# One-core attention and routed feed-forward layer: the overflow sums of both attention tests moved, the ones product and the weighting set two heads apart, the function tables loaded by small activations of their own

## The chip, the core and the metric

The kernel runs on one core of a Trainium2 chip, as one program. The metric is the device time of one execution in microseconds. PE is TensorE (PEld its weight loads), DVE is VectorE, ACT is ScalarE, POOL is GpSimd, SP is SyncE, which here only issues transfers; L793 is line 793 of the kernel before.

## The reference

One layer on x (512 tokens by 512 columns) with three residual steps, each behind a layer norm:

```python
x = x + cross_attention(layernorm(x), ctx)       # 16 heads of 32, 8192 keys, softmax, biases
x = x + self_attention(layernorm(x))             # 16 heads of 32, 512 keys, causal, ALiBi bias
x = x + feed_forward(layernorm(x))               # 8 experts of hidden size 2048, each token by one
```

The cross attention clips its scores at 10,000 and replaces everything by the mean where a softmax gives a NaN. The kernel computes both softmaxes without subtracting a maximum, adds up what would show an overflow, and has a general path (general_cross, general_self) which runs only when that test fails. With the inputs used here it does not run.

## The kernel before

The program is a row of blocks; each block has one hand-written, in-order instruction queue for each engine, the queues wait for each other on semaphores, and a block begins when every engine has finished the block before. Three blocks touch the change.

**The output block (test_and_output, L797 to L893).** The loop of the cross attention leaves a numerator `oacc` and partial denominators `dacc`, in G = 4 groups of four heads. PE adds the denominators over the partitions with a product with ones (L848). For each group DVE takes a reciprocal (L876) and multiplies (L878, the division), ACT adds the bias of v (L887, `o_ready`), and PE multiplies by Wo (L856), four matmuls for a group, so that all four output tiles are complete only after the fourth group. DVE adds the residual (L882). SP loads meanwhile Wo, x, the four weights of the self attention and, last in its queue, the biases of the experts (L835, `bias_in`). ACT waits for these after its four groups, splits them (L891), POOL makes the low halves (L869) and SP stores them (L839). Then ACT calls `sums` four times (L789): three activations over 128x512 with an accumulated output, of the denominators, of their reciprocals and of the numerators times zero.

**The self attention (self_attention, L948 to L1219).** DVE and ACT make the layer norm (L63 to L78, with a square root on ACT, L71). PE transposes the result (L86), ACT keeps the high halves (L1193, `xh_kept`), DVE the low ones (L1139, `xl_kept`); POOL makes the low halves of the three weights (L1032, `wl_done`). PE projects q and k of groups 0 and 1, then v, then groups 2 and 3 (L1050, L1064), twelve matmuls for each of q and k of a group: high by high, low by high, high by low weights. ACT and DVE split q and k, and SP and POOL stack them by DMA (L1000, L1009); q and k of groups 2 and 3 are stacked by SP while the first heads run, and `scores(8)` is the first to need them.

Then the score stage. `scores(h)` (L1079, L1081) fills one of two sets of three PSUM banks; ACT takes the exponentials (L1215) of head h into one of two buffers, each for the four heads of a group. After `scores(4g + 6)`, PE computes for group g the ones product into bank 7 and, right behind it, the weighting into bank 6 (both L1091). DVE takes the reciprocal of bank 7 (L1161) and multiplies (L1164, `o_kept`). The order of PE, and the order of ACT:

```python
for h in range(H):
    if h + 2 < H: scores(h + 2)
    if h and h % HG == 0: weighted(h // HG - 1)   # ones product, then weighting
```

```python
    act.activation(pr[...], ps[...], ACT.Exp)     # head h
    if h % HG == 2 and h > HG: test(h // HG - 1)  # three sums
```

So ACT makes the sums of group g between the exponentials of heads 4g + 6 and 4g + 7. Exponentials of head 8 and later wait for the weighting whose buffer they take over. After the last group PE multiplies by the output weights (L1123: four groups, four tiles), DVE adds the residual and takes the moments of the next layer norm (L1172, L63), and a few small instructions compare all sums with their limits (L1178 to L1182).

**The router block (in feed_forward, L1645 to L1809).** SP issues 4 MB of expert weights, then eight small constants (`loaded`), then stores. ACT and DVE make the layer norm, PE transposes and computes the gate logits (L1674) once the constants are in. A chain of small DVE instructions follows.

## Time and profile before

| what | value |
|---|---|
| median of 3 runs | 1258.57 us (1258.38 to 1261.2) |
| the profiled execution's own time | 1259.11 us, span 1257.5 us |
| loop of the cross attention and what is ahead of it | 0 to 828.2 us |
| output block | 828.2 to 858.8 us |
| self attention | 858.8 to 979.8 us |
| router block | 979.8 to 1022.9 us |
| loop over the tiles of the experts | 1022.9 to 1257.5 us |

All times in the rows are microseconds from the start of the span. A row of a timeline merges like instructions; "idle before" in brackets is how long the engine stood idle ahead of it, and behind the arrow stands what ended this. PEclk is the TensorE clock granted in a stretch, 1.00 for 2.4 GHz and 0.50 for 1.2 GHz.

### The profile page before, as it was taken

Reading aid. Unit: us, or ns where it says so; the run is one execution under the profiler, and the core shown is the slowest. Engines: PE = TensorE matmul, PEld = TensorE weight load, DVE = VectorE, ACT = ScalarE, POOL = GpSimd, SP = SyncE. Lnnn points to the kernel's source line nnn. Section 1 sums busy time; section 2 is a strip of 40 time slices with the busy share of each in tenths; the row PEclk is TensorE's granted clock in tenths of the full one; section 3 lists DMA queues with packets and bytes.
Section 4 is the critical chain, followed back from the end, with each engine's and each line's share of the span. In section 5 each row is a group of like instructions: output and inputs, shape, how many; then the busy total and the mean of one; then the engine's idle time right before and its main releaser. Section 6 shows DMA issues by size and latency. Waiting matters only on the chain. (4 is left out here: it accounts for less than half of the span.)

```text
span 1257.5 us, 17162 instructions
## 1 busy us (share of the span) xinstructions
PE 1138.7 (91%) x5961; PEld 712.0 (57%) x5961; DVE 976.9 (78%) x689; ACT 823.3 (65%) x932; POOL 183.9 (15%) x169
## 2 busy tenths in 40 slices
PE   5699999999999999999999999875978329999997
PEld 3355555555555555555555555324853318887776
DVE  4488988989888898889889888985223356888887
ACT  3177777777777777777777777725342216777776
POOL 2010100101101101111101100015100011343233
PEclk9899999999999999999999999997988559999999
DMA  7844344343343442443433434164620747899982
GB/s 224 192 118 121 83 111 104 92 123 93 99 125 80 112 123 70 124 110 82 125 97 95 115 78 101 34 212 77 150 52 1 289 173 244 351 358 343 346 334 86
DMA packets 73064, 183.83 MB, mean 146 GB/s; under 512 B 13851, under 2 KB 14875, under 8 KB 64238
## 3 DMA queue, kind: packets, MB, share of 16 engines
q1 hardware_dynamic: 69232, 172.77, 46.2%
q0 software_dynamic: 3792, 10.55, 3.2%
q8 instruction: 22, 0.36, 0.1%
q14 instruction: 18, 0.15, 0.0%
HBM read 101.32 MB, written 5.41 MB: 85 GB/s over the span
## 5 line engine op out<-in xcount | busy, mean ns | idle before, releaser
L520 DVE TENSOR_TENSOR den_acc<-den_acc,probs 128x2048 f32<-128x2048 f32 x192 | 456.0, 2375 | 96.5 <-ACT probs L399 89.8
L399 ACT ACTIVATE probs<-psum 128x1024 f32<-128x1024 f32 x384 | 382.2, 1027 | 191.2 <-PE psum L301 179.5
L301 PE MATMUL psum<-wide,k_stack 128*128 128x512 f32 x1024 | 338.8, 414 | 17.1 <-DMA wide<-qh 10.6
L301 PEld LDWEIGHTS psum<-wide,k_stack 128*128 128x128 f32 x1024 | 173.2, 190 | 177.0 <-issue 105.6
L338 PE MATMUL psum<-probs,v 128*32 128x512 f32 x1536 | 191.1, 600 | 0.0
L170 POOL TENSOR_TENSOR ctx_l<-ctx_raw,ctx_h 128x512 fp32r<-128x512 f32 x48 | 80.4, 1678 | 631.1 <-ACT ctx_h L403 631.1
L1606 DVE TENSOR_TENSOR wsplit_l<-w,wsplit_h 128x2048 fp32r<-128x2048 f32 x68 | 154.6, 2286 | 8.4 <-ACT wsplit_h L1602 7.8
L520 DVE TENSOR_TENSOR den_acc<-den_acc,x 128x2048 f32<-128x2048 f32 x64 | 153.0, 2390 | 0.1
L1602 ACT CAST wsplit_h<-w 128x2048 fp32r<-128x2048 f32 x68 | 129.8, 1912 | 16.7 <-PE psum L1923 16.7
L399 ACT ACTIVATE x<-psum 128x1024 f32<-128x1024 f32 x128 | 126.2, 1025 | 0.2 <-PE psum L301 0.2
L284 PE MATMUL psum<-wv_h,ctx_h 128*128 128x512 f32 x192 | 77.0, 401 | 12.7 <-DVE wv_l L480 12.5
L338 PEld LDWEIGHTS psum<-probs,v 128*32 128x32 f32 x1536 | 36.9, 109 | 84.8 <-issue 84.5
L284 PE MATMUL psum<-wv_l,ctx_h 128*128 128x512 f32 x192 | 76.6, 399 | 0.0
L284 PE MATMUL psum<-wv_h,ctx_l 128*128 128x512 f32 x192 | 76.4, 398 | 0.0
L287 PE MATMUL psum<-ctx_h,wk_h 128*128 128x512 f32 x192 | 75.8, 395 | 0.0
L287 PE MATMUL psum<-ctx_h,wk_l 128*128 128x512 f32 x192 | 75.5, 393 | 0.0
L287 PE MATMUL psum<-ctx_l,wk_h 128*128 128x512 f32 x192 | 75.0, 391 | 0.0
L338 PE MATMUL psum<-x,v 128*32 128x512 f32 x512 | 66.6, 592 | 0.0
L388 ACT ACTIVATE k_split<-psum,cols 128x512 fp32r<-128x512 f32 x64 | 43.9, 687 | 18.2 <-PE psum L287 18.2
L1923 PE MATMUL psum<-wsplit_l,xg_h 128*128 128x512 f32 x132 | 53.0, 402 | 0.0
L1923 PE MATMUL psum<-wsplit_h,xg_h 128*128 128x512 f32 x132 | 53.0, 402 | 0.0
L1923 PE MATMUL psum<-wsplit_h,xg_l 128*128 128x512 f32 x132 | 52.9, 401 | 0.0
(229 smaller groups left out, 1407.1 us busy)
## 6 DMA issues: line engine op xcount, KB each, us to landing
w<-in_w SPq DMA_DIRECT2D x68, 1024.0 KB, 6.5
k_stack<-k_split SPq DMA_DIRECT2D x512, 128.0 KB, 2.7
ctx_raw<-in_ctxT SPq DMA_DIRECT2D x16, 768.0 KB, 4.8
wide<-qh SPq DMA_DIRECT2D x8, 256.0 KB, 6.2
q_stack_s<-qh_s SPq DMA_DIRECT2D x8, 256.0 KB, 4.0
x_in<-in_x SPq DMA_DIRECT2D x1, 1024.0 KB, 10.7
wq<-in_Wq SPq DMA_DIRECT2D x1, 1024.0 KB, 11.5
wide<-ql SPq DMA_DIRECT2D x4, 256.0 KB, 5.6
```

Of the source, the lines that this page charges most:

```text
L170: pool.tensor_tensor(cl[par][:, k, :], craw[:, k, :], ch[par][:, k, :].bitcast(F32), ALU.subtract).then_inc(cl_done, 1)
L284: last = pe.matmul(bank(ps, 6), c[:, k, cols], w[:, k, :], start=(m == 0), stop=(m == 8))
L287: last = pe.matmul(bank(ps, 7), w[:, k, cols], c[:, k, :], start=(m == 0), stop=(m == 8))
L301: last = pe.matmul(sbank(j), ks[:, g, j, c * P:c * P + P], qs[:, j, g, :], start=True, stop=True)
L338: last = pe.matmul(ps[D * j:D * j + D, (4 + g % 2) * 512:(5 + g % 2) * 512], vb[par][:, c, hd:hd + D], pr[i % RING][:, j, :], start=(c == ...
L388: act.activation(khl[g % 2][:, 0, :], bank(ps, 7), ACT.Identity, bias=s.bk[:, g:g + 1]).then_inc(kh_kept, 1)
L399: act.activation(pr[i % RING][:, 2 * pair:2 * pair + 2, :], ps[:, pair * 1024:pair * 1024 + 1024], ACT.Exp).then_inc((ea_done, eb_done)[pa ...
L520: dve.tensor_tensor(dacc[:, g, :, :], dacc[:, g, :, :], pr[i % RING][:, :, :], ALU.add).then_inc(den_added, 1)
L1602: act.copy(wh[i % HC][:, :, :], raw[i][:, :, :]).then_inc(wh_done, 1)
L1606: dve.tensor_tensor(wl[i % HC][:, :, :], raw[i][:, :, :], wh[i % HC][:, :, :].bitcast(F32), ALU.subtract).then_inc(wl_done, 1)
L1923: mm = pe.matmul(out, x[a][:, xcols, :], w[b], start=False, stop=(last and m == 2))
```

## The change

- Of the three sums of a group, ACT keeps two. The third, over the numerators, becomes an accumulated output of the division: the multiplication on DVE is now a tensor_tensor_reduce (`divide`). The comparison takes one small instruction more, since this slot is now multiplied by zero before it is compared.
- In the output block ACT makes the two sums of a group right behind that group's `o_ready`, and the split of the biases, with its wait for their load, is moved from behind the fourth group to behind the third.
- In the self attention PE starts the first projection when the first bank has been read, and waits for all low halves only ahead of the first product that uses them.
- `weighted` is split: the ones product keeps its place, the weighting comes two heads later (after `scores(4g + 8)`). The sums of a group come one head later on ACT, behind head 4g + 7.
- The square root of the layer norm goes ahead of the first weight copy on ACT. A one-column exponential behind the third weight copy, and a one-column square root ahead of the last group's sums, bring in the function tables.

```diff
--- before.py
+++ after.py
@@ -784,14 +784,20 @@
         general_heads(s, d, kT_d, v_d, even, oacc)
 
 
-def sums(act, s, layer, g, junk, den, rden, o, junk_free):
+def sums(act, s, layer, g, junk, den, rden, junk_free):
 
     at = (layer * G + g) * 3
-    for i, (src, scale) in enumerate(((den, 1.0), (rden, 1.0), (o, 0.0))):
-        if 3 * g + i:
-            act.wait_ge(junk_free, 3 * g + i)
-        act.activation(junk[:, :], src, ACT.Copy, scale=scale, accum_out=s.sums[:, at + i:at + i + 1])\
-           .then_inc(junk_free, 1)
+    for i, src in enumerate((den, rden)):
+        if 2 * g + i:
+            act.wait_ge(junk_free, 2 * g + i)
+        act.activation(junk[:, :], src, ACT.Copy, accum_out=s.sums[:, at + i:at + i + 1]).then_inc(junk_free, 1)
+
+
+def divide(dve, s, layer, g, out, o, rden):
+
+    at = (layer * G + g) * 3 + 2
+    return dve.tensor_tensor_reduce(out=out, in0=o, in1=rden, scale=1.0, scalar=0.0, op0=ALU.mult, op1=ALU.add,
+                                    accum_out=s.sums[:, at:at + 1])
 
 
 def test_and_output(s, d, oacc, dacc, x_out):
@@ -875,22 +881,23 @@
                     dve.wait_ge(den_made, g + 1)
                     dve.reciprocal(rden[:, g, :], bank(ps, g)).then_inc(rec_done, 1)
                     dve.wait_ge(rec_done, g + 1)
-                    dve.tensor_tensor(on[:, g, :], oacc[:, g, :], rden[:, g, :], ALU.mult).then_inc(div_done, 1)
+                    divide(dve, s, 0, g, on[:, g, :], oacc[:, g, :], rden[:, g, :]).then_inc(div_done, 1)
                 for t in range(NT):
                     dve.wait_ge(y_made, t + 1)
                     dve.wait_ge(out_sum, t + 1)
                     dve.tensor_tensor(x_out[:, t, :], x[:, t, :], bank(ps, 4 + t), ALU.add)
+
             @block.scalar
             def _(act):
                 for g in range(G):
                     act.wait_ge(div_done, g + 1)
                     act.activation(on[:, g, :], on[:, g, :], ACT.Identity, bias=s.bv[:, g:g + 1])\
                        .then_inc(o_ready, 1)
-                act.wait_ge(bias_in, 32)
-                for i in range(2):
-                    act.copy(bh[i][:, :], braw[i][:, :]).then_inc(bias_high, 1)
-                for g in range(G):
-                    sums(act, s, 0, g, junk, bank(ps, g), rden[:, g, :], oacc[:, g, :], junk_free)
+                    sums(act, s, 0, g, junk, bank(ps, g), rden[:, g, :], junk_free)
+                    if g == G - 2:
+                        act.wait_ge(bias_in, 32)
+                        for i in range(2):
+                            act.copy(bh[i][:, :], braw[i][:, :]).then_inc(bias_high, 1)
 
 
 def cross_output(s, d, oacc, x_out):
...
@@ -1036,7 +1043,6 @@
             @block.tensor
             def _(pe):
                 s.ln.tensor_turn(pe, 1, xn)
-                pe.wait_ge(xl_kept, NC)
 
                 parts = ((0, 0), (0, 1), (1, 0))
 
@@ -1046,7 +1052,13 @@
                         for a, b in parts:
                             if g == 0 and a == 1:
                                 pe.wait_ge(wl_done, i + 1)
+                            if g == 0 and b == 1:
+                                pe.wait_ge(xl_kept, NC)
                             for k in range(NC):
+                                if g == 0 and i == 0 and n < NC:
+                                    pe.wait_ge(xh_kept, k + 1)
+                                    if k == 0:
+                                        pe.wait_ge(xl_kept, 1)
                                 last = pe.matmul(bank(ps, 2 * g + i), (wh, wl)[a][i][:, k, g * P:g * P + P],
                                                  xnT[b][:, k, :], start=(n == 0), stop=(n == 3 * NC - 1))
                                 n += 1
@@ -1093,13 +1105,18 @@
                                              tile_position=(0, D * j), skip_group_check=True)
                     return last
 
-                def weighted(g):
+                def denominators(g):
 
                     pe.wait_ge(e_done, g * HG + HG)
                     if g:
+                        pe.wait_ge(r_done, g)
+                        pe.wait_ge(junk_free, 2 * g - 1)
+                    over_keys(g, 7, lambda c, h: s.ones[:, 0:D]).then_inc(den_made, 1)
+
+                def weighted(g):
+
+                    if g:
                         pe.wait_ge(o_kept, g)
-                        pe.wait_ge(junk_free, 3 * g - 2)
-                    over_keys(g, 7, lambda c, h: s.ones[:, 0:D]).then_inc(den_made, 1)
                     over_keys(g, 6, lambda c, h: v[:, c, h * D:h * D + D]).then_inc(o_made, 1)
 
                 pe.wait_ge(alibi_in, 64)
@@ -1114,7 +1131,10 @@
                     if h + 2 < H:
                         scores(h + 2)
                     if h and h % HG == 0:
+                        denominators(h // HG - 1)
+                    if h > HG and h % HG == 2:
                         weighted(h // HG - 1)
+                denominators(G - 1)
                 weighted(G - 1)
 
                 for g in range(G):
@@ -1157,11 +1177,11 @@
 
                     dve.wait_ge(den_made, g + 1)
                     if g >= 2:
-                        dve.wait_ge(junk_free, 3 * (g - 2) + 2)
+                        dve.wait_ge(junk_free, 2 * g - 2)
                     dve.reciprocal(rden[g % 2][:, :], bank(ps, 7)).then_inc(r_done, 1)
                     dve.wait_ge(r_done, g + 1)
                     dve.wait_ge(o_made, g + 1)
-                    dve.tensor_tensor(oT[:, g, :], bank(ps, 6), rden[g % 2][:, :], ALU.mult).then_inc(o_kept, 1)
+                    divide(dve, s, 1, g, oT[:, g, :], bank(ps, 6), rden[g % 2][:, :]).then_inc(o_kept, 1)
 
                 dve.wait_ge(causal_in, 16)
                 for g in range(G - 1):
@@ -1174,9 +1194,12 @@
                     dve.wait_ge(x_done, t + 1)
                     s.ln.vector_moments(dve, 2, x_out, t)
                     if t == 0:
-                        dve.wait_ge(junk_free, 3 * G)
-                        dve.tensor_tensor(fine[:, :], s.sums[:, :], limit[:, :], ALU.is_le).then_inc(fine_done, 1)
+                        dve.wait_ge(junk_free, 2 * G)
+                        dve.wait_ge(o_kept, G)
+                        dve.tensor_tensor(fine[:, :], s.sums[:, :], limit[:, 0, :], ALU.mult).then_inc(fine_done, 1)
                         dve.wait_ge(fine_done, 1)
+                        dve.tensor_tensor(fine[:, :], fine[:, :], limit[:, 1, :], ALU.is_le).then_inc(fine_done, 1)
+                        dve.wait_ge(fine_done, 2)
                         dve.tensor_reduce(okm[:, :], fine[:, :], AX.X, ALU.min).then_inc(min_done, 1)
                 dve.wait_ge(sum_made, 1)
                 dve.tensor_scalar(bad[:, :], ps[:, 4 * 512:4 * 512 + 1], float(P), None, ALU.is_lt)
@@ -1185,13 +1208,14 @@
             def _(act):
 
                 act.wait_ge(s.w_loaded, 64)
+                s.ln.scalar_roots(act, 1)
                 act.copy(wh[0][:, :, :], w[0][:, :, :]).then_inc(wh_done, 1)
-                s.ln.scalar_roots(act, 1)
                 act.copy(wh[1][:, :, :], w[1][:, :, :]).then_inc(wh_done, 1)
                 for k in range(NC):
                     act.wait_ge(s.ln.turned, NC + k + 1)
                     act.copy(xnT[0][:, k, :], bank(ps, k)).then_inc(xh_kept, 1)
                 act.copy(wh[2][:, :, :], w[2][:, :, :]).then_inc(wh_done, 1)
+                act.activation(junk[:, 0:1], s.eps[:, :], ACT.Exp)
                 for g in range(2):
                     act.wait_ge(proj, 2 * g + 2)
                     act.copy(khl[:, 0, g, :], bank(ps, 2 * g + 1)).then_inc(k_step, 1)
@@ -1205,8 +1229,7 @@
                 def test(g):
 
                     act.wait_ge(r_done, g + 1)
-                    act.wait_ge(o_kept, g + 1)
-                    sums(act, s, 1, g, junk, bank(ps, 7), rden[g % 2][:, :], oT[:, g, :], junk_free)
+                    sums(act, s, 1, g, junk, bank(ps, 7), rden[g % 2][:, :], junk_free)
 
                 for h in range(H):
                     act.wait_ge(s_made, h + 1)
@@ -1214,8 +1237,9 @@
                         act.wait_ge(o_made, h // HG - 1)
                     act.activation(pr[h // HG % 2][:, h % HG, :], ps[:, 1536 * (h % 2):1536 * (h % 2) + TOT], ACT.Exp)\
                        .then_inc(e_done, 1)
-                    if h % HG == 2 and h > HG:
+                    if h % HG == 3 and h > HG:
                         test(h // HG - 1)
+                act.activation(s.ln.std[:, 0:1], s.eps[:, :], ACT.Sqrt)
                 test(G - 1)
 
 
@@ -2122,7 +2146,7 @@
         both = np.concatenate([top, low, np.zeros((26, H, T), np.float32)])
         arrays[name] = np.ascontiguousarray(both.reshape(32, G, HG, T).transpose(0, 2, 1, 3))
     arrays["causal"] = np.ascontiguousarray((np.tril(np.full((P, P), -1e30, np.float32), -1)))
-    arrays["limit"] = np.array([[1e20, 1e6, 0.0]] * G + [[1e37, 1e25, 0.0]] * G, np.float32).reshape(-1)
+    arrays["limit"] = np.array([[[1, 1, 0]] * (2 * G), [[1e20, 1e6, 0]] * G + [[1e37, 1e25, 0]] * G], np.float32).reshape(2, -1)
 
     dist = np.arange(P)[:, None] + (T - P) - np.arange(T)[None, :]
     arrays["strip"] = np.where(dist >= 0, -dist, NEG).astype(np.float32)
```

## Rows read from the trace of the kernel before

**Rows 1.** Timeline of ACT in the output block.
```profile
846.40 0.72 ACT L887 ACTIVATE o_divided<-o_divided,cols 128x512 f32<-128x512 f32 x1 [3.27 <-DVE o_divided L878]
849.29 0.42 ACT L891 CAST bias_h<-bias 128x128 fp32r<-128x128 f32 x2 [2.17 <-DMA bias<-in_b]
...
858.30 0.19 ACT L793 ACTIVATION_READ_ACCUMULATOR junk<-o_acc 128x1 f32 x1
```

**Rows 2.** Timeline of PE and of DVE in the output block.
```profile
847.18 3.70 PE L856 MATMUL psum<-wo_t,o_divided 128*128 128x512 f32 x8 [0.29 <-ACT o_divided L887]
...
850.91 0.69 DVE L882 TENSOR_TENSOR x<-x_t,psum 128x512 f32<-128x512 f32 x1 [0.17 <-PE psum L856]
```

**Rows 3.** Timeline of the first 18 us of the self attention, all engines.
```profile
860.68 1.28 ACT L71 ACT_TABLE_LOAD   x1
861.18 0.36 DVE L66 BATCH_NORM_AGGREGATE ln_mv<-ln_stats 128x2 f32<-128x6 f32 x4
...
866.82 1.29 DVE L1139 TENSOR_TENSOR xnT_l<-psum,xnT_h 128x512 fp32r<-128x512 f32 x2 [2.38 <-ACT xnT_h L1193]
...
869.36 1.61 PE L1050 MATMUL psum<-xnT_h,wq_high 128*128 128x512 f32 x4 [2.62 <-DVE xnT_l L1139]
...
873.55 4.60 POOL L1032 TENSOR_TENSOR wv_low<-wv_s,wv_high 128x2048 fp32r<-128x2048 f32 x1
...
875.65 1.07 PE L1050 MATMUL psum<-xnT_h,wk_low 128*128 128x512 f32 x4
```

**Rows 4.** Timeline of ACT in the score stage.
```profile
904.56 1.28 ACT L1215 ACT_TABLE_LOAD   x1
905.85 2.37 ACT L1215 ACTIVATE probs_s<-psum 128x1280 f32<-128x1280 f32 x2
...
920.38 0.60 ACT L793 ACTIVATE junk_s<-psum 128x512 f32<-128x512 f32 x1 [5.34 <-DVE oT L1164]
...
922.48 2.34 ACT L1215 ACTIVATE probs_s<-psum 128x1280 f32<-128x1280 f32 x2
```

**Rows 5.** Timeline of PE in the score stage.
```profile
909.83 0.51 PE L1079 MATMUL psum<-q_stack_s,k_stack_s 128*128 128x512 f32 x1 [0.24 <-ACT probs_s L1215]
...
910.97 0.49 PE L1079 MATMUL psum<-q_stack_s,k_stack_s 128*128 128x512 f32 x1
...
913.69 2.36 PE L1091 MATMUL psum<-probs_s,ones 128*32 128x512 f32 x32
...
915.87 2.34 PE L1091 MATMUL psum<-probs_s,v_s 128*32 128x512 f32 x32
...
920.75 0.47 PE L1079 MATMUL psum<-q_stack_s,k_stack_s 128*128 128x512 f32 x1 [1.31 <-issue]
...
954.23 4.49 PE L1091 MATMUL psum<-probs_s,ones 128*32 128x512 f32 x32 [4.23 <-ACT probs_s L1215]
...
960.86 14.00 PE L1123 MATMUL psum<-wo_s,oT 128*128 128x512 f32 x32
```

**Rows 6.** SP's timeline, and its transfers with KB and us to landing.
```profile
909.55 7.19 SPq L1009 DMA_DIRECT2D k_stack_s<-khl_s  x8
...
k_stack_s<-khl_s SPq DMA_DIRECT2D x4, 256.0 KB, 3.9
```

**Rows 7.** Timeline of DVE, first group's reciprocal and the comparison.
```profile
916.20 3.36 DVE L1161 RECIPROCAL rden_s<-psum 128x512 f32<-128x512 f32 x1 [10.93 <-PE psum L1091]
...
973.87 0.15 DVE L1178 TENSOR_TENSOR fine<-sums_tested,limit 128x24 f32<-128x24 f32 x1
```

**Rows 8.** Timeline of ACT and of PE at the head of the router block.
```profile
982.20 1.28 ACT L71 ACT_TABLE_LOAD   x1 [17.06 <-issue]
...
998.63 7.00 PE L1674 MATMUL psum<-gate_w,xnT 128*128 128x8 f32 x32 [10.31 <-DMA iotaT<-in_iota]
```

**Rows 9.** Windows: us, busy time of each engine, PEclk, DMA share, GB/s.
```profile
924.70:931.00 6.30, 6.30 (x36) 3.58 (x39) 0.00 (x0) 2.60 (x3) 0.00 (x0) 0.50 0.00 0
...
949.90:954.20 4.30, 0.10 (x1) 0.00 (x0) 0.84 (x2) 3.25 (x7) 0.00 (x0) 0.73 0.00 0
```

More of the change, by code:

```diff
@@ L979, in self_attention @@
         causal, same = sb("causal", [P, P], F32R), sb("same", [P, P], F32R)
-        okm, fine, limit = sb("ok_min", [P, 1]), sb("fine", [P, 6 * G]), sb("limit", [P, 6 * G])
+        okm, fine, limit = sb("ok_min", [P, 1]), sb("fine", [P, 6 * G]), sb("limit", [P, 2, 6 * G])
         (wh_done, wl_done, xh_kept, xl_kept, proj, q_step, k_step, ql_done, kl_done, v_kept, alibi_in, causal_in) = \
@@ L1017, in _ @@
             def _(sp):
-                sp.dma_start(limit[:, :], d["limit"].partition_broadcast(P)).then_inc(causal_in, 16)
+                sp.dma_start(limit[:, :, :], d["limit"].partition_broadcast(P)).then_inc(causal_in, 16)
                 stack_q(sp, 0)
```

## The prediction

> **What bounds the kernel now.** I read first the windows by stage, then the timeline of each engine in the three blocks that the change touches, then the windows of short stretches for the clock. The loop of the cross attention and the loop over the expert tiles are left as they are; all that can move is 152 us, from 828.2 on. There no engine is busy throughout: each block is a chain of waits.
>
> In the output block the sums come last. ACT has the fourth group's bias added from 846.40, then waits for the experts' biases until 849.29, and from there its row of sums runs until 858.49 [rows 1], while PE ends at 850.88 and DVE at 851.60 [rows 2]. The next block begins at 858.77.
>
> In the self attention PE's first projection starts at 869.36, when DVE has its low halves [rows 3]. In the score stage a head costs ACT 1.2 us and PE 1.14 us (909.83 to 910.97), a ones product 2.2 us and a weighting 2.3 us at full clock [rows 4, 5]. That is about 9 us of PE for a group, and 7 us of ACT. Yet a group takes 13.5 (from the first ones product at 913.69 to the fourth at 954.23 [rows 5]): ACT, behind head 6, waits 5.34 us for the division before it can make sums, takes 2.1 us for three of them (920.38 to 922.48), and only then has its exponential of head 7 [rows 4], for which PE stands [rows 5, 9]. The chain is ones product, weighting, reciprocal (3.36 us [rows 7]), division, sums, exponential, scores, and nothing of it overlaps. After such stalls PE also runs at half clock: PEclk 0.50 for the 6.3 us after 924.70, and 0.73 on average in the stall at 949.90 [rows 9]; the ones product behind that stall takes from 954.23 to about 958.5 in place of 2.2 us [rows 5].
>
> **The output block.** Eight sums instead of twelve; one costs 0.73 us (849.71 to 858.49 over twelve [rows 1]), so a pair is 1.5 us and fits in the 3.27 us that ACT waits between divisions [rows 1]. All but the last pair leave the end of the block. Against this stands the moved wait: the casts now stand ahead of the fourth group on ACT, and their data come at 849.29 [rows 1]. The transfers are the same and start at the same time, so they still do. Queued behind are the fourth group's bias add, its pair of sums, PE's last four matmuls and DVE's four residual tiles. Casts until 849.7, bias add until 850.4, PE from 850.43 instead of 847.18; DVE ends 4.42 us after PE's start [rows 2], at 854.85; the last sums are done by 852. The block would end 3.6 us earlier.
>
> But PE now stands idle from 846.9 to 850.4, which before it did not (0.29 us [rows 2]). The stall of 4.23 us ahead of 954.23 dropped the clock to 0.50, and a slow stretch lasts 4 to 7 us [rows 5, 9]. The last product is 3.7 us at full clock, 7.3 us if all is at half: then the block gains nothing. Ends: 3.6 and 0 us; I take the middle, as the clock can fall late or rise within the product: **-1.9 us**.
>
> The Trainium skill ("TensorE: Matmul & The Clock Gate", section on HAM oscillation) has the same rule and it speaks against this edit: waits between short bursts of matmuls throttle the array again, and each burst pays anew. Without that rule the sum below would be 1.7 us lower, with it in full 1.9 us higher.
>
> **The division with a sum.** No row shows a tensor_tensor_reduce. Nearest are the plain division, 0.69 us like every DVE pass over 128x512 (850.91 [rows 2]), and the reciprocal, 3.36 us [rows 7]. Its work is that of the multiplication with a running sum, so I take 0.7 to 0.9 us. In the output block the fourth division is then done by 847.2, hidden by the wait until 849.7 up to a price of 1.5 us each; in the score stage the replay below gives the same end up to 1.4 us. Cost 0.
>
> **The start of the self attention.** The table load and root now go first: the load (1.28 us [rows 3]) ends 1.3 us after the block's start, while the moments are ready 2.77 us after it (861.18 plus 0.36), so the root comes at 861.6 instead of 861.98: 0.4 us. The weight copies behind it are later, the second ends at 865.6, just ahead of the first bank to be copied. The Trainium skill ("ScalarE: Activation LUTs", "What ACT_TABLE_LOAD costs") counts a drain of 1.38 us on top of the load; here the next activation follows the load within 0.02 us (904.56 to 905.85 [rows 4]). By the page the sum would be some 1.4 us lower.
>
> PE's first product needs one low half, not four: DVE's first starts at 866.82 and takes 0.69, less 0.4 us: PE starts at 867.2 instead of 869.36. The first product with low weights of k has to wait for POOL, whose second part ends at 873.55 [rows 3], now 873.2; before it ran at 875.65. So the gain is capped at 2.45 us. If PE stays slow for as long as before, it is 2.15 us; if the slow stretch falls on all of its early work, 1.5. I take **-2.2 us** for all this. POOL's third part comes 2 us ahead of the product that needs it.
>
> The one-column exponential takes the load of 904.56 out of ACT's way. It gives nothing: the heads up to 7 only wait earlier. SP's stacking of k for heads 8 on goes out from 909.55 to 916.74 and lands 3.9 us later [rows 6], and `scores(8)` at 920.75 waited for just that (head 6's exponential was long done) [rows 5]. It hangs on the projections and moves with them alone.
>
> **The score stage.** I replayed the three queues: each instruction starts when its engine is free and its semaphores are there, with the prices above, 0.1 to 0.3 us for a hand-over. With the order and the slow stretches of before it gives 960.8 for the start of the output product; the row says 960.86 [rows 5]. With the new order, on the same clock of times (the shift of the blocks ahead left out):
> - Heads 0 to 7 run through, head 7 ends at 917; ones product of group 0 at 912.4, reciprocal done 918, its two sums 918.2 to 919.7.
> - PE idles from 915.6 to 920.7, so `scores(8)` is slow (until 922.9), and the weighting behind it too (until 926.7). Head 8 takes over the buffer that this weighting reads: it starts at 926.9, 3.3 us **later** than before. This is the change's new wait.
> - From there a group is 9.6 us: heads 8 to 10 follow each other, head 11 waits for the ones product in front of its scores (ends 933.8), sums 935.1 to 936.5, head 12 at 936.5. Head 15 ends at 943.4.
> - The last ones product waits for the first sum of group 2, which waits for the reciprocal: 945.5 to 947.6, weighting until 949.9, output product at 949.9 instead of 960.86.
>
> That is **-10.9 us**. The assumption in it is the slow stretch, until 926. None at all gives -13.5, until 928 gives -10.1, a second dip of 5 us gives -7.9. The output product (three groups before it needs the last division) covers the last reciprocal as before. Afterwards one more small comparison of 0.15 us [rows 7] stands on DVE's path: **+0.2 us**. The last square root's load lies under the reciprocal.
>
> **The router block.** The load at 982.20 is gone, if the table is still there after the branch. Either way it is worth 0: PE's gate product starts at 998.63, released by the landing of the constants [rows 8], which SP issues from the block's start. Without that cover it would be 1.3 us.
>
> **Sum.** -1.9 - 2.2 - 10.9 + 0.2 = -14.8 us. From the profiled execution's 1259.11 us that is 1244.3; the median of the runs is 0.54 below that execution: **1243.8 us**. The case's own range is 1240.5 to 1247.5.
>
> **Rivals.**
> - The clock stays up (15 in 100): full in the output block, hardly slow at head 8. -3.6 - 2.4 - 13 + 0.2 is -18.8, 1239.8 us. For it: PE is denser than before; against it: both stalls are as long as those that dropped it.
> - More slow clock (17 in 100): output block -0.2, projections -1.5, a second dip in the score stage -7.9: -9.4, 1249.2 us.
> - The division with a sum costs as much as a reciprocal (4 in 100), 2.7 us more: the fourth division of the output block comes at 857.2 in place of 846.4, so that block ends 3.9 us later than before; with -2.2, -10.4 and +0.2 the kernel is at -8.5, 1250.1 us. Only that it is another kind of instruction speaks for it.
> - The split does not do what it says (6 in 100): head 8 shows that a wait can come in place of the old one. If groups 1 and 2 do the same, what is left is the projections and half the output block, about -3.5 us, 1255 us.
> - On the other side (3 in 100): PE's clock stays at 0.50 from the stall ahead of head 8 on, through the output product. The replay puts that product's start at 969.3 (+8.5) and it delays the tiles by 11.2 us more: +15.8, 1274 us. Each microsecond at half clock costs half; it decides once 30 us more than assumed are slow. Rows show 4 to 7 us at a time, after stalls that are now fewer.
>
> My case has 55 in 100. The range is 1239.5 to 1250 us. Within 0.3% (3.8 us) is about what a measurement can tell from no change: faster by more 0.91, within 0.06, slower 0.03.
>
> **What the profile after would show.** ACT's casts of the biases at 849.3 with the fourth bias add behind them, PE's last product of the block at 850.4, with PEclk to read there; the block boundary between 855 and 858.5. PE's first projection 8.4 us after that boundary in place of 10.6, k's low weights next behind POOL. `scores(8)` still some 17.2 us after the end of the projections; head 8 right behind the first weighting; ones products 10 us apart in place of 13.5 (the first gap longer); half clock once in the score stage and not three times. A load on ACT in or out of the router block without any effect on 998.6's distance from its start. Wrong would make it: a division with a sum above 1.5 us, sums or copies on ACT that hold up the first bank, slow clock over more than 10 us, or a transfer of the biases that depends on more than its place in the queue.

## The result, and the profile after

The kernel after takes 1244.74 us (median of 4 runs, 1242.62 to 1247.34), the kernel before 1258.47 (4 runs, 1255.22 to 1261.2): ratio 0.9889, 95% interval 0.9863 to 0.9915. It is 13.7 us faster, where 14.8 were forecast; the time forecast was 1243.8 us, with a range of 1239.5 to 1250. The profiled execution of after took 1242.94 us, span 1241.3.

The windows of both kernels, cut at the boundaries of the blocks. Columns: window and its length, busy us of PE, PEld, DVE, ACT and POOL, PEclk, DMA share, GB/s. First before, then after; the third line of the first fence and the last of the second run from the first exponential of the self attention to its output product.

```profile
828.20:858.77 30.57, 18.41 (x64) 6.89 (x64) 19.62 (x12) 11.73 (x31) 6.04 (x6) 0.96 0.65 223
858.77:979.80 121.03, 97.16 (x578) 66.95 (x578) 42.85 (x56) 42.53 (x58) 19.82 (x15) 0.87 0.33 71
905.85:960.86 55.01, 42.95 (x371) 27.00 (x370) 14.22 (x7) 25.31 (x34) 0.00 (x0) 0.81 0.23 52
```

```profile
826.40:855.04 28.64, 20.11 (x64) 7.46 (x64) 19.70 (x16) 8.40 (x22) 6.06 (x6) 0.94 0.70 238
855.04:963.53 108.49, 92.01 (x578) 64.06 (x578) 44.08 (x61) 41.50 (x53) 20.11 (x16) 0.93 0.37 80
963.53:1006.20 42.67, 13.82 (x62) 13.27 (x62) 21.55 (x79) 11.35 (x10) 2.57 (x3) 0.54 0.66 251
900.98:944.33 43.35, 38.10 (x376) 24.69 (x375) 14.47 (x11) 24.87 (x30) 0.00 (x0) 0.96 0.31 71
```

Of the 16.2 us between the two spans, 12.5 are in the self attention and 1.9 in the output block. Another 1.8 are in the untouched part ahead (828.20 against 826.40); executions of one kernel differ by as much and more (after: 1242.62 to 1247.34 us). ACT and PE do almost the same work in the score stage (25.3 against 24.9 us, 371 and 376 matmuls). What went is idle time, and slow clock: PEclk 0.81 became 0.96, and PE's busy time for this work fell from 42.95 to 38.10 us.

**What became of the rows.** ACT of after, from the output block to the router block; columns as in [rows 1]. It answers [rows 1, 3, 4, 8].

```profile
842.55 0.19 ACT L793 ACTIVATION_READ_ACCUMULATOR junk<-rden 128x1 f32 x1
...
847.54 0.42 ACT L900 CAST bias_h<-bias 128x128 fp32r<-128x128 f32 x2 [4.80 <-DMA bias<-in_b]
847.87 0.72 ACT L894 ACTIVATE o_divided<-o_divided,cols 128x512 f32<-128x512 f32 x1
...
857.89 1.28 ACT L71 ACT_TABLE_LOAD   x1 [7.99 <-DVE ln_mv L66]
859.19 0.30 ACT L71 ACTIVATE ln_std<-ln_mv,eps 128x4 f32<-128x4 f32 x1
...
912.43 1.24 ACT L1238 ACTIVATE probs_s<-psum 128x1280 f32<-128x1280 f32 x1 [2.28 <-PE psum L1093]
914.70 0.60 ACT L793 ACTIVATE junk_s<-psum 128x512 f32<-128x512 f32 x1 [1.03 <-DVE rden_s L1181]
...
921.04 2.37 ACT L1238 ACTIVATE probs_s<-psum 128x1280 f32<-128x1280 f32 x2 [4.89 <-PE psum L1103]
...
966.23 1.28 ACT L71 ACT_TABLE_LOAD   x1 [19.09 <-issue]
```

In the output block the last bias add now stands behind the casts and their 4.80 us wait. The block ends with the residual tiles of DVE, not with a row of sums. PE of after (it answers [rows 2, 3, 5]) shows the price, and then the score stage:

```profile
848.64 5.40 PE L862 MATMUL psum<-wo_t,o_divided 128*128 128x512 f32 x8 [3.48 <-ACT o_divided L894]
...
864.86 2.05 PE L1062 MATMUL psum<-xnT_h,wq_high 128*128 128x512 f32 x4 [0.85 <-DVE xnT_l L1159]
...
899.75 0.39 PE L1091 MATMUL psum<-q_stack_s,k_stack_s 128*128 128x512 f32 x1
...
908.81 2.36 PE L1103 MATMUL psum<-probs_s,ones 128*32 128x512 f32 x32
915.66 0.47 PE L1091 MATMUL psum<-q_stack_s,k_stack_s 128*128 128x512 f32 x1 [3.26 <-issue]
916.86 4.05 PE L1103 MATMUL psum<-probs_s,v_s 128*32 128x512 f32 x32
923.56 2.36 PE L1103 MATMUL psum<-probs_s,ones 128*32 128x512 f32 x32
933.24 2.36 PE L1103 MATMUL psum<-probs_s,ones 128*32 128x512 f32 x32
939.89 2.36 PE L1103 MATMUL psum<-probs_s,ones 128*32 128x512 f32 x32 [0.77 <-ACT junk_s L793]
...
944.33 14.00 PE L1143 MATMUL psum<-wo_s,oT 128*128 128x512 f32 x32
```

The last product of the output block takes 5.40 us in place of 3.70. In the score stage one new wait is left: head 8 (921.04 on ACT) waits 4.89 us for the first weighting, which needs 4.05 us instead of 2.3. From there the ones products stand 9.68 and 6.65 us apart. The gap ahead, with head 8's wait in it, is 14.75. Before, the three gaps were 13.5 us on average.

DVE of after: the division with a sum (it answers the plain division of [rows 2] and the comparison of [rows 7]).

```profile
843.96 0.69 DVE L799 CUSTOM_DVE_ANT_0 o_divided<-o_acc,rden 128x512 f32<-128x512 f32 x1
844.58 0.08 DVE L799 DVE_READ_ACCUMULATOR2_ANT sums_tested<- 128x1 f32 x1
...
957.35 0.16 DVE L1199 TENSOR_TENSOR fine<-sums_tested,limit 128x24 f32<-128x24 f32 x1
957.54 0.18 DVE L1201 TENSOR_TENSOR fine<-fine,limit 128x24 f32<-128x24 f32 x1
```

### The profile page after: what moved, and what is told of

Same layout as the page of the kernel before. It is cut to its first block and busy times, and to the rows that moved or that the text cites. A ratio compares the mean times of both kernels' runs of the same rounds, so it can differ in the third digit from the quotient of the medians.

```text
span 1241.3 us, 17159 instructions
## 1 busy us (share of the span) xinstructions
PE 1132.3 (91%) x5961; PEld 707.7 (57%) x5961; DVE 978.3 (79%) x698; ACT 819.3 (66%) x919; POOL 184.2 (15%) x169
```

## The experiments

All are timed against the kernel before, which was run again in each session: its median was 1257.17 us beside the a runs, 1261.51 beside the b runs, 1257.24 beside c and d. So two kernels of different sessions are compared by their ratios, and the medians alone can mislead by some 4 us. The score stage runs from the first exponential to the output product. "Replay" is that stage worked out from the order of the three queues and their semaphores, with full-clock durations; it is an estimate, and what is above it is put down to slow clock and small change. The block of the self attention starts where the output block ends. All columns but the medians and ratios are from one profiled execution of each kernel.

| kernel | median us | ratio (95%) | output block | block start to first exponential | score stage, replay | PEclk in it |
|---|---|---|---|---|---|---|
| before | 1258.47 | | 30.6 | 47.06 | 55.0, 46.2 | 0.81 |
| after | 1244.74 | 0.9889 (0.9863 to 0.9915) | 28.6 | 45.92 | 43.4, 41.3 | 0.96 |
| a1_casts_last | 1240.97 | 0.9857 (0.9826 to 0.9887) | 25.4 | 46.21 | 44.2 | 0.92 |
| a2_together | 1246.15 | 0.9889 (0.9854 to 0.9924) | 29.7 | 46.23 | 46.3, 41.1 | 0.89 |
| a3_sums_early | 1247.46 | 0.9913 (0.9883 to 0.9943) | 26.8 | 45.77 | 49.5, 44.4 | 0.90 |
| a4_third_sum | 1254.16 | 0.9966 (0.9949 to 0.9984) | 28.5 | 46.13 | 54.1, 47.6 | 0.87 |
| b1_root_first | 1242.37 | 0.9860 (0.9823 to 0.9896) | 26.9 | 43.98 | 44.8 | 0.92 |
| b2_w0_early | 1240.88 | 0.9844 (0.9814 to 0.9873) | 29.9 | 45.35 | 39.7, 39.0 | 1.00 |
| b3_three_edits | 1236.79 | 0.9816 (0.9787 to 0.9846) | 25.3 | 44.87 | 39.8 | 1.00 |
| b4_k_by_pool | 1235.89 | 0.9802 (0.9773 to 0.9831) | 25.4 | 44.65 | 39.4 | 1.00 |
| c1_pe_late | 1245.91 | 0.9915 (0.9898 to 0.9931) | 28.4 | 48.24 | 44.4 | 0.92 |
| c2_split_only | 1262.04 | 1.0050 (1.0032 to 1.0068) | 30.6 | 47.02 | 58.7, 52.6 | 0.88 |
| c3_one_head_later | 1251.27 | 0.9954 (0.9929 to 0.9978) | 30.7 | 47.08 | 48.1, 42.3 | 0.89 |
| d1_together_again | 1241.19 | 0.9867 (0.9839 to 0.9895) | 25.4 | 44.07 | 44.7, 41.1 | 0.92 |

The table also shows how much one execution scatters. After, a1, b1 and c1 have the same order in the score stage, which took 43.4, 44.2, 44.8 and 44.4 us in them. The seven kernels with after's output block needed 26.8 to 29.9 us for it. Of the kernels made from after, only a4, b3 and b4 have ratios whose intervals stand clear of its own; for the others the readings rest on the stages.

**a1_casts_last**: the kernel after with the casts behind all groups.

```diff
                     sums(act, s, 0, g, junk, bank(ps, g), rden[:, g, :], junk_free)
-                    if g == G - 2:
-                        act.wait_ge(bias_in, 32)
-                        for i in range(2):
-                            act.copy(bh[i][:, :], braw[i][:, :]).then_inc(bias_high, 1)
+                act.wait_ge(bias_in, 32)
+                for i in range(2):
+                    act.copy(bh[i][:, :], braw[i][:, :]).then_inc(bias_high, 1)
```

> The change with the split of the experts' biases (and its wait for their load) put back behind the fourth group of the output block; the pairs of sums stay where the change puts them. Theory (the moved wait holds up the fourth bias add, and the idle time it makes on PE drops the clock for the last product): that product starts at 845.5 on the clock of the changed kernel's trace in place of 848.64 and takes 3.7 us in place of 5.4, DVE ends at 850 in place of 854.8, and the block then ends with the stores of the biases, near 852: 25.9 us long in place of 28.64, 2.7 us less in all. Rival (the block hangs on the biases' load whatever the order): 28 us or more, no change in the whole.

PE, ACT and DVE of a1, timelines of the output block and the start of the next:

```profile
846.75 3.70 PE L862 MATMUL psum<-wo_t,o_divided 128*128 128x512 f32 x8 [0.30 <-ACT o_divided L894]
...
848.81 0.42 ACT L899 CAST bias_h<-bias 128x128 fp32r<-128x128 f32 x2 [0.79 <-DMA bias<-in_b]
...
853.18 2.47 DVE L63 BATCH_NORM_STATS2 ln_stats<-x 128x6 f32<-128x512 f32 x4 [2.01 <-PEq L829]
```

PE no longer stands idle and its product is back at 3.70 us. The block takes 25.4 us, 3.3 less than in after. So the moved casts took back more than half of what the earlier sums gave there: 1.9 us of gain in place of 5.2. The clock is only a part of this: at 3.70 us for the product (a3, b1) the block with the moved casts still takes 26.8 to 26.9 us, against 25.3 to 25.4 in the four kernels without them (a1, b3, b4, d1). Now DVE is idle 2.01 us at the boundary, behind SP's stores of the split biases.

**a2_together, a3_sums_early, a4_third_sum**: the kernel after with one part of the score stage's change undone in each.

```diff
--- a2_together
                         denominators(h // HG - 1)
-                    if h > HG and h % HG == 2:
                         weighted(h // HG - 1)
--- a3_sums_early
-                    if h % HG == 3 and h > HG:
+                    if h % HG == 2 and h > HG:
                         test(h // HG - 1)
--- a4_third_sum (junk_free counts three for a group again)
-                    divide(dve, s, 1, g, oT[:, g, :], bank(ps, 6), rden[g % 2][:, :]).then_inc(o_kept, 1)
+                    dve.tensor_tensor(oT[:, g, :], bank(ps, 6), rden[g % 2][:, :], ALU.mult).then_inc(o_kept, 1)
...
                     act.wait_ge(r_done, g + 1)
-                    sums(act, s, 1, g, junk, bank(ps, 7), rden[g % 2][:, :], junk_free)
+                    act.wait_ge(o_kept, g + 1)
+                    sums3(act, s, 1, g, junk, bank(ps, 7), rden[g % 2][:, :], oT[:, g, :], junk_free)
```

> The change with the weighting put back right behind the ones product of its group on PE; two sums, one head later, and the sum in the division stay. Replay of the queues with the changed kernel's durations: the output product starts 0.2 us earlier than in the changed kernel (within 2.2 us either way by where the slow clock falls), so the split is worth nothing. Rival (the split is what pays, since scores and exponentials run beside the weighting and the reciprocal): the start moves 4 to 6 us later and the kernel loses as much.

> The change with the two sums put back behind head 4g+6 on ACT, one head earlier. Replay: the output product starts 3.0 us later (1.7 to 3.3 with other slow stretches), since ACT waits for the reciprocal with head 4g+7 behind it. Rival (only the wait for the division cost time, the reciprocal is short enough): no more than 0.5 us.

> The change with a plain division in the self attention and the third sum, over the divided output times zero, back on ACT behind the other two, so that the three wait for the division and with it for the weighting two heads later; the position behind head 4g+7 stays. Replay: the output product starts 6.3 us later, as ACT waits for the weighting with head 4g+8 behind it. Rival (an activation more for each group is all that it costs): 4 times 0.7, at most 3 us.

Score stage against after's 43.4 us: +3.0 with the weighting together (a2), +6.2 with the sums a head earlier (a3), +10.8 with the third sum back on ACT (a4). The third sum ties ACT to the division, and the weighting now comes late, so this one undo loses nearly everything: 54.1 us, before 55.0. The split hardly counts here: a2 has the same ratio as after, by the replay it is even 0.2 us shorter, and its 46.3 us are 1.5 to 3.0 above the four executions with after's order. The replays forecast -0.2, +3.0 and +6.3; what a3 and a4 lost beyond that (3.2 and 4.5 us) is not in the order of the queues, and the clock was lower in both (0.90 and 0.87). So a3's 6.2 us lie outside what was expected (1.7 to 3.3), though not on the side of its rival.

In a3 the last product of the output block, after an idle gap of 3.49 us, took 3.70 us, where the same work took 5.40 in after and 6.71 in b2. First a3, then b2:

```profile
848.59 3.70 PE L862 MATMUL psum<-wo_t,o_divided 128*128 128x512 f32 x8 [3.49 <-ACT o_divided L894]
```

```profile
850.01 6.71 PE L862 MATMUL psum<-wo_t,o_divided 128*128 128x512 f32 x8 [3.49 <-ACT o_divided L894]
```

**b1_root_first**: in the kernel after, only the wait for the weights goes behind the root.

```diff
-                act.wait_ge(s.w_loaded, 64)
                 s.ln.scalar_roots(act, 1)
+                act.wait_ge(s.w_loaded, 64)
```

> The change with ACT's wait for the four weights moved from ahead of the layer norm's square root to behind it, so that one wait and not two stands ahead of the root. Theory (with two waits in a row the table load comes to stand behind the second, as in the changed kernel; with one it stands ahead of it, as at the exponentials of the kernel before): the load is at the block's start, the root 2.8 us behind it in place of 4.1, PE's first projection 8.5 us behind it in place of 9.8, and the first scores 0.9 to 1.3 us earlier in their block. Rival (the load waits for the moments in any case): no change in the block.

ACT of b1 at the start of the self attention, which began at 854.42:

```profile
854.42 1.28 ACT L71 ACT_TABLE_LOAD   x1 [3.42 <-PEq L829]
...
857.25 0.30 ACT L71 ACTIVATE ln_std<-ln_mv,eps 128x4 f32<-128x4 f32 x1 [1.54 <-DVE ln_mv L66]
```

In after the load comes 2.85 us into the block, behind the wait for the moments, and the root at 4.15. Here the load runs at the block's start, hidden, and the root at 2.8. The weights had long landed in both; what changed is that two waits in a row (weights, moments) became one. The first exponential comes 1.94 us earlier than in after, more than expected (0.9 to 1.3). Of this 1.3 us are the root: b2, with the root late but its projections at full clock like b1's (the first took 1.17 us in both, 2.05 in after), has its first exponential at 45.35, 1.37 us behind b1's 43.98. The remaining 0.6 us is the clock of the projections. PE of b1, then of b2:

```profile
862.92 1.17 PE L1062 MATMUL psum<-xnT_h,wq_high 128*128 128x512 f32 x4 [0.92 <-DVE xnT_l L1159]
```

```profile
867.55 1.17 PE L1062 MATMUL psum<-xnT_h,wq_high 128*128 128x512 f32 x4 [0.97 <-DVE xnT_l L1159]
```

**b2_w0_early**: in the kernel after the first weighting goes one head earlier, so that head 8 doesn't wait for it.

```diff
-                    if h > HG and h % HG == 2:
+                    if h == HG + 1 or h > 2 * HG and h % HG == 2:
                         weighted(h // HG - 1)
```

> The change with the weighting of group 0 alone one head earlier on PE, right behind the scores of head 7, in the time in which PE waits for the stacked k of head 8. Theory (head 8's exponential waits for that weighting, which the changed kernel puts behind head 8's scores): head 8 starts 0.2 to 0.3 us behind the end of its scores, the stall on PE falls from 3.3 us to under 2 and no slow clock follows; from the first exponential to the output product 39.6 us (replay; 41 with slow clock) in place of 43.35. Rival (head 8 hangs on the stacked k alone): within 1 us of 43.35.

39.7 us, as expected. The clock is at 1.00 throughout and the stage is 0.7 us from the replay in the table (the expectation's had 39.6). In the whole run the ratio is 0.9844 against 0.9889 with intervals that overlap; the profiled execution had its last product in the output block at 6.71 us.

**b3_three_edits** is a1, b1 and b2 together. **b4_k_by_pool** adds to b3 that POOL issues the stacking of k for heads 8 on, in place of SP:

```diff
-                stack_k(sp, 2)
...
                 stack_k(pool, 0)
+                stack_k(pool, 2)
```

> Three edits of the change together: the split of the biases behind the fourth group, the wait for the weights behind the square root, the weighting of group 0 one head earlier. If they add up, 3.2, 0.9 to 1.3 and 2.4 to 3.8 us: 6.5 to 8.3 us below the changed kernel, near 1237. Rival (what one block gives back the next takes, as transfers have less time): under 4 us.

> The same three edits, and the stacking of k for groups 2 and 3 issued by POOL in place of SP behind its stacking of q. Theory (SP issues 16 transfers one behind the other for 13.8 us, the last lands 3.9 us later, and the scores of head 8 wait for it; the data moved meanwhile, 3.2 MB at 200 GB/s, are below the 380 GB/s that the loads of the output block reach): the scores of head 8 start 3 to 6 us earlier against those of head 0, and the stage is 1 to 2 us shorter, since it then hangs on head 8's turn on PE and ACT. Rival (the DMA engines, 0.9 busy in that stretch, are what it waits for): less than 0.5 us.

b3 is 7.9 us below after by the medians, 9.2 by the ratios; 6.5 to 8.3 were expected. The windows of the score stage in b2 and b3 (columns as above), one fence each:

```profile
903.10:942.84 39.74, 36.27 (x377) 24.13 (x376) 14.48 (x11) 24.86 (x30) 0.00 (x0) 1.00 0.34 77
```

```profile
898.18:937.96 39.78, 36.26 (x376) 24.13 (x376) 14.48 (x11) 24.87 (x30) 0.00 (x0) 1.00 0.34 77
```

b4 had its rival come true. `scores(8)` came 14.73 us after the first exponential, in b3 15.19, so 0.46 us earlier. Two queues filled together, but each landing took longer: 7.1 us for k in this row of b4 (KB each, us from issue to landing), where SP alone had 3.9 [rows 6], and 5.8 for SP's q, where b3 had 4.0.

```profile
k_stack_s<-khl_s POOLq DMA_DIRECT2D x4, 256.0 KB, 7.1
```

Over the 17 us up to `scores(8)` the DMA engines had the same share in both, 0.82, at the same 186 GB/s, with 0.94 in the 5 us from 903 in b3 and 0.99 in the 5 us from 900 in b4. So a second queue did not move more data in that time, which speaks for the engines as the bound. It is no proof: POOL's stacks of the first groups, issued while SP issued its own, also took 7.2 us to land in the kernel before, and how long POOL's stacks take alone no run shows. b4 and b3 can't be told apart by their times.

**c1_pe_late**: in the kernel after PE waits again for all low halves ahead of the first projection.

```diff
                 s.ln.tensor_turn(pe, 1, xn)
+                pe.wait_ge(xl_kept, NC)
...
-                            if g == 0 and b == 1:
-                                pe.wait_ge(xl_kept, NC)
                             for k in range(NC):
-                                if g == 0 and i == 0 and n < NC:
-                                    pe.wait_ge(xh_kept, k + 1)
-                                    if k == 0:
-                                        pe.wait_ge(xl_kept, 1)
```

> The change with PE's first projection waiting again for all four low halves. Theory (the earlier start is worth its 1.9 us less what falls on half clock): first projection 1.9 us later in its block, the first exponential 1.2 us later (0.9 to 1.7), at 47.1 us behind the block's start in place of 45.8 to 46.2. Rival (POOL's low halves of the weights of k bound it, or the clock takes all of it): within 0.4 us.

The first projection starts 11.5 us into the block in place of 9.8, and the first exponential comes 2.3 us later, above what was expected (up to 1.7). The whole can't be told apart from after (0.9915 against 0.9889). So PE's early start is worth about 2 us, as the prediction had it, in the pair of profiled executions: 1.7 of start, and 0.6 of projections at a lower clock in c1 (35.5 against 34.9 us). The late root and slow clock hid this.

**c2_split_only** and **c3_one_head_later** are edits of the kernel before: c2 the split alone, with three sums at their old place; c3 one digit, the three sums behind head 4g + 7.

```diff
--- c2_split_only
                     if h and h % HG == 0:
+                        denominators(h // HG - 1)
+                    if h > HG and h % HG == 2:
                         weighted(h // HG - 1)
+                denominators(G - 1)
                 weighted(G - 1)
--- c3_one_head_later
-                    if h % HG == 2 and h > HG:
+                    if h % HG == 3 and h > HG:
                         test(h // HG - 1)
```

> The kernel before with the split alone: ones product where it was, weighting two heads later, three sums behind head 4g+6 with their wait for the plain division. Replay at full clock: from the first exponential to the output product 52.6 us where the same replay gives 46.2 for the kernel before, since ACT now also waits for the weighting that stands two heads further on; with slow clock 6 to 8 us above the 55.0 measured before, so the kernel is slower than before by that. Rival (the split is what gains): 5 us or more below 55.0.

> The kernel before with one digit changed: the three sums of a group stand behind head 4g+7 and not behind head 4g+6. Replay at full clock: 42.3 us from the first exponential to the output product in place of 46.2; if the slow clock goes with the stalls, down to that from 55.0 (43 to 47 with one or two slow stretches), 8 to 12 us for the kernel. Rival (the order of the sums alone gives only the 3.9 us of the replay, the slow clock stays): 51 us.

ACT of c2, then of c3, at head 6 to 8:

```profile
914.56 1.24 ACT L1223 ACTIVATE probs_s<-psum 128x1280 f32<-128x1280 f32 x1 [0.26 <-PE psum L1081]
...
924.97 0.60 ACT L793 ACTIVATE junk_s<-psum 128x512 f32<-128x512 f32 x1 [9.17 <-DVE oT L1172]
...
927.07 2.35 ACT L1223 ACTIVATE probs_s<-psum 128x1280 f32<-128x1280 f32 x2
```

```profile
918.33 1.24 ACT L1215 ACTIVATE probs_s<-psum 128x1280 f32<-128x1280 f32 x1 [4.44 <-PE psum L1081]
919.46 0.59 ACT L793 ACTIVATE junk_s<-psum 128x512 f32<-128x512 f32 x1
...
921.56 2.34 ACT L1215 ACTIVATE probs_s<-psum 128x1280 f32<-128x1280 f32 x2
```

The split alone makes the kernel slower, by 0.5%: the sums still need the division, the division the weighting, and this now stands two heads later, so ACT waits 9.17 us where it waited 5.34 [rows 4]. The stage is 3.7 us longer than before, where 6 to 8 were expected. One head later alone gains 0.5%: by the time of head 7 (which itself waits 4.44 us for its scores, behind ones product and weighting) the division is done and the sums follow without a wait (919.46). Its stage of 48.1 us lies between what the two theories gave (43 to 47, and 51); the kernel gains some 6 us and not 8 to 12. So one digit gives 6.9 of the 11.7 us that the whole change gives in this stage, with the third sum still on ACT.

**d1_together_again**: b3 with each weighting right behind its ones product.

```diff
                         denominators(h // HG - 1)
-                    if h == HG + 1 or h > 2 * HG and h % HG == 2:
                         weighted(h // HG - 1)
```

> The kernel of the three edits with all weightings put back right behind their ones products. Replay at full clock: 41.1 us from the first exponential to the output product against 39.0 for the three edits (39.8 measured): the split, without the stall ahead of head 8, is worth 2.1 us. Rivals: nothing (within 0.5 us), or over 4 us.

4.9 us more than b3 in the score stage, 2.1 of them by the replay (41.1 against 39.0 for b2's order); the rest goes with the clock, 0.92 in place of 1.00. By its number this is the second rival (over 4 us), and the theory's 2.1 us left the clock out. The split is worth something after all, once head 8 doesn't wait for it.

## Why the prediction was right, and where it was wrong

**The output block**, forecast -1.9, measured -1.9, and by the mechanism named: the block ends without the sums, PE idles 3.48 us, and the last product comes out between full and half clock. That it met the middle is chance. The same eight matmuls behind the same gap of 3.48 to 3.50 us took 3.70 us in a3 and b1, 5.26 in c1, 5.40 in after and a4, and 6.54 and 6.71 in a2 and b2. The block with them took from 26.8 to 29.9 us, before 30.6: most of the range of 0 to 3.6 us was real. By the rule of the Trainium skill ("TensorE: Matmul & The Clock Gate", on HAM oscillation) each burst behind such a wait pays anew. Five of the seven traces agree; in a3 and b1 nothing was paid.

**The start of the self attention**, forecast -2.2, measured -0.27 from the block's start to the first score matmul (44.98 against 44.71): this is the step that failed. It said that the load ends 1.3 us after the block's start and that the root comes 0.4 us earlier. In the profile of after the load stands behind the moments, and the root comes 4.15 us into the block, before 3.21. So it is 0.9 us later, not 0.4 earlier. Everything behind it (the low halves of POOL, the first projection at 9.8 instead of the forecast 8.4) is late by that. The rest is more of the projections at half clock, 34.9 us against 34.4 for all of them. b1 shows the cause: with one wait ahead of the root instead of two the load is hidden, the first projection starts at 8.5, and the first exponential comes 1.94 us sooner, 1.3 of them by the root (b2 against b1). Up to the first score matmul the step is +2.0 us for the late root and the slow clock (c1, 47.0, against before, 45.0) and -2.3 for PE's early start (after, 44.7, against c1).

**The load of the exponential**, forecast at nothing, gave 0.9 us of distance between the first score matmul and the first exponential (2.10 us before, 1.23 after). For the end it is nothing, as forecast, since `scores(8)` hangs on the stacks.

**The score stage**, forecast -10.9, measured -12.5 from the first score matmul to the output product (57.11 against 44.58); from the first exponential it is 11.7. The mechanism was the one forecast: heads 0 to 7 without a long stall (the longest, 2.28 us at head 7, is for its scores behind the ones product), one new wait at head 8, groups of 9.6 us (9.68), one slow stretch in place of three. Two terms were mis-sized. `scores(8)` came 15.9 us behind the first score matmul, in before 17.0, as the stacks landed 1.1 us sooner. This is no effect of the change: c2 and c3, which stack as the kernel before does, had it at 15.97 and 16.11, so the profiled execution of before was late there. And the slow stretch at head 8 was shorter: from `scores(8)` to head 8 5.4 us in place of the assumed 6.2. The window of PE there, in after:

```profile
916.70:920.50 3.80, 3.80 (x31) 1.41 (x33) 0.00 (x0) 0.00 (x0) 0.00 (x0) 0.57 0.00 0
921.00:944.00 23.00, 21.78 (x241) 13.47 (x245) 10.51 (x9) 13.88 (x18) 0.00 (x0) 1.00 0.01 1
```

From head 8 to the output product the replay gave 23.0 us, the trace has 23.3.

What the prediction did not separate, the experiments do in part. At full clock the order is worth 4.9 us by the replay (46.2 to 41.3), an estimate; the other 6.8 of the 11.7 would be clock and the late `scores(8)` of before. The traces show the clock's part in PE's busy time: 42.95 us before, 38.10 in after, 36.27 in b2 for the same products at 1.00. So the slow clock lengthened PE's work by 6.7 us before and by 1.8 in after, and 4.9 of the 11.7 us are that on PE alone. It goes with the stalls: b2, whose longest gap ahead of a PE product in this stage was 1.43 us, runs at 1.00. And of the three edits it is the sums' independence of the division and their later place that give the gain (a4, a3, c3), while the split alone costs (c2) and here gives next to nothing (a2), because head 8's new wait eats it (b2, d1).

**The division with a sum**, forecast 0.7 to 0.9 us and hidden: 0.69 plus 0.08. **The tail**, forecast +0.2: 19.20 against 18.94 us from the output product to the block's end. **The router block**, forecast 0: the load is still there, at 966.23, although the last table that ACT had loaded, at 940.52, was the root's. It has no effect: the gate product starts 18.4 us after the block's start, before 18.8 [rows 8].

The sum was 14.8 us, the medians differ by 13.7. The start missed by 1.9 us and the score stage by 1.6 the other way, so the total was nearer than its steps, and that is luck. Of the rivals, the dear division is ruled out by its 0.69 us, and groups 1 and 2 brought no wait like head 8's.

Left open: what decides whether the clock falls in the 3.5 us gap of the output block, and how the gain of the score stage divides exactly between order and clock.

## What to carry to other kernels

Look in a chain of waits for the consumer that needs a late product only for a side result (here a test), and try first to move that consumer later (one digit gave 6.9 us of the stage here) or to cut the tie: moving the work apart without either made the kernel slower. Price a stall on TensorE twice, once as idle time and once as the half-clock stretch behind it, and keep this second price as a range. An instruction that brings a table load with it wants at most one wait ahead of it.

## What the runs showed that was not expected

- With one wait ahead of the root, the automatic table load ran before that wait; with two waits in a row it ran only when both were over. It came at the block's start in the four kernels with one wait (b1, b3, b4, d1), and 2.85 us into the block in after and at much the same place in the other six with two. That is 1.3 us of difference for the root. The Trainium skill ("ScalarE: Activation LUTs", "What ACT_TABLE_LOAD costs") counts a drain of 1.38 us on top of the load. The trace does not agree: the next activation follows 0.02 us behind the load (857.89 plus 1.28, then 859.19).
- One gap of 3.5 us ahead of the same eight matmuls gave durations from 3.70 to 6.71 us in seven executions of different kernels with the same output block.
- Issuing the stacks of 256 KB from two queues in place of one lengthened the landing of k from 3.9 to 7.1 us (now from POOL) and of q from 4.0 to 5.8, and moved `scores(8)` by 0.46 us.
